# Reordering the threshold search inside the rounds of the second attention

### What is the reference?

```python
dots = jnp.einsum('bhid,bhjd->bhij', q, k) * QK_SCALE
dots = jnp.einsum('hg,bgij->bhij', W_pre_th, dots)
dots = jnp.where(causal[None, None], mask_value, dots)
top = jax.lax.top_k(dots, TOPK)[0]          # TOPK = 64
vk = top[..., -1:]
dots = jnp.where(dots < vk, mask_value, dots)
attn = jax.nn.softmax(dots, axis=-1)
attn = jnp.einsum('hg,bgij->bhij', W_post_th, attn)
out = jnp.einsum('bhij,bhjd->bhid', attn, v)
```

### What was edited?

VectorE masks pair i right behind the first piece of pair i+3, before its other pieces, and makes count 1 of pair i+2 behind the segment maxima of pair i. ScalarE makes count 0 of pair i+3 where count 2 of pair i+2 stood, and count 2 behind the staging copies. GpSimd computes `move0` (pair i+3) and then `move1` and `move2` (pair i+2), behind `start` and `finish`; `move1` stood ahead of `start`, and `move0` last. TensorE blends the second pieces of pair i+3 behind the first group of `back` rather than behind two, and the third pieces before `back` of the second unit. Waits are changed to the new order.

```diff
--- before.py
+++ after.py
@@ -1451,11 +1451,11 @@
                         nc.gpsimd.memset(ex[:], 0.0).then_inc(ex_zero, 1)
                         for i in range(-3, PR):
                             move3(i + 1)
-                            move1(i + 2)
                             start(i + 3)
                             finish(i + 1)
+                            move0(i + 3)
+                            move1(i + 2)
                             move2(i + 2)
-                            move0(i + 3)
 
                     @block.tensor
                     def _(pe):
@@ -1536,13 +1536,14 @@
                         blend(0, (0, 1))
                         for i in range(-3, PR + 1):
                             tiles = tiles_at(i)
-                            back(i - 1, 0, 0, 2)
+                            back(i - 1, 0, 0, 1)
                             blend(i + 3, (2, 3))
+                            back(i - 1, 0, 1, 2)
                             for tile in tiles[:1]:
                                 scores(*tile)
                             back(i - 1, 0, 2, 4)
+                            blend(i + 3, (4, 5))
                             back(i - 1, 1, 0, 1)
-                            blend(i + 3, (4, 5))
                             for tile in tiles[1:2]:
                                 scores(*tile)
                             back(i - 1, 1, 1, 4)
@@ -1574,12 +1575,13 @@
                             if j == 0:
                                 act.wait_ge(*((start_ready, p + 1) if k == 0 else (moved[k - 1], p - SOUGHT[0] + 1)))
                                 if k == 3:
-                                    act.wait_ge(seen0, sought(min(p + 1, PR - 1)) + 2)
+                                    act.wait_ge(seen2, sought(p) + 2)
                                 elif k == 2:
                                     at_least(act, seen3, sought(p - 1) + 2 if p - 1 in SOUGHT else 0)
-                                    act.wait_ge(seen0, sought(p) + 2)
+                                    act.wait_ge(seen0, sought(min(p + 1, PR - 1)) + 2)
                                 else:
-                                    at_least(act, seen2, sought(p - 1) + 2 if p - 1 in SOUGHT else 0)
+                                    at_least(act, seen3, sought(p - 2) + 2 if p - 2 in SOUGHT else 0)
+                                    at_least(act, seen2, sought(p - 2) + 2 if p - 2 in SOUGHT else 0)
                             else:
                                 act.wait_ge((seen0, None, seen2, seen3)[k], sought(p) + 1)
                             nc.scalar.activation(junk[:, 0:w], xs[:, p % 4, j, 0:w], ACT.Sign, scale=-1.0,
@@ -1649,14 +1651,14 @@
                             back(i - 1, 0, 2, 4)
                             count4(i + 1, 1)
                             back(i - 1, 1, 0, 1)
-                            count(i + 2, 2, 0)
+                            count(i + 3, 0, 0)
                             back(i - 1, 1, 1, 2)
-                            count(i + 2, 2, 1)
+                            count(i + 3, 0, 1)
                             back(i - 1, 1, 2, 4)
                             for tile in tiles[1:]:
                                 stage(*tile)
                             for j in range(2):
-                                count(i + 3, 0, j)
+                                count(i + 2, 2, j)
                             for j in range(2):
                                 exps(i + 1, j)
                         gather(G - 1)
@@ -1734,7 +1736,7 @@
                             dve.wait_ge(seen4, sought(p) + 2)
                             done()
                             for j in range(2):
-                                counted(p + 2, j)
+                                counted(p + 1, j)
                                 nc.vector.scalar_tensor_tensor(wk[:, j, 0:w], below[:, j, 0:w], BIG, xs[:, p % 4, j, 0:w],
                                                                ALU.mult, ALU.min).then_inc(masked, 1)
 
@@ -1789,14 +1791,16 @@
 
                         for i in range(-3, PR):
                             prepare(i + 3, 0, 1)
-                            count(i + 2)
-                            prepare(i + 3, 1, 3)
                             if i in SOUGHT:
                                 mask(i)
+                                prepare(i + 3, 1, 3)
                                 sift(i)
+                                count(i + 2)
                                 choose(i)
                                 keep(i, [kept[:, i, j:j + 1] for j in range(2)])
                                 continue
+                            prepare(i + 3, 1, 3)
+                            count(i + 2)
                             if i >= 0:
                                 if wide(i) >= TOPK:
                                     done()
```

### What did one profiled run look like?

The page is one execution under the profiler, slowest core; times in us unless marked ns, Lnnn a source line. Parts: engine busy times, 40 slices in busy tenths (PEclk is TensorE's granted clock), DMA queues, the critical chain, the costliest instruction groups (busy, mean ns, idle before and its releaser), DMA issues. The chain is left out here.

```text
span 2909.3 us, 55067 instructions
## 1 busy us (share of the span) xinstructions
PE 2094.2 (72%) x15932; PEld 1154.5 (40%) x15932; DVE 1973.8 (68%) x7867; ACT 1714.0 (59%) x3745; POOL 905.3 (31%) x3437
## 2 busy tenths in 40 slices
PE   2699968567777777776576998675677777677765
PEld 1333343334444444444342333423444444444453
DVE  4377724397888787879224774246988888887871
ACT  2267735237777777777222776252577877777751
POOL 1000000026665554535020000000466665454430
PEclk9899968557888788887786999695677988888887
DMA  2300012123333343431223000112233343343303
GB/s 76 94 1 0 0 35 91 43 69 84 94 105 110 96 119 104 120 98 39 77 80 76 1 0 13 48 70 64 71 88 95 108 121 107 104 114 109 91 5 106
DMA packets 182199, 212.90 MB, mean 73 GB/s; under 512 B 75496, under 2 KB 155512, under 8 KB 181112
## 3 DMA queue, kind: packets, MB, share of 16 engines
q1 hardware_dynamic: 181912, 209.56, 25.6%
HBM read 112.40 MB, written 96.99 MB: 72 GB/s over the span
## 5 line engine op out<-in xcount | busy, mean ns | idle before, releaser
L1511 PE MATMUL pc<-mix,ex 128*128 128x128 f32 (+2 forms) x2560 | 509.2, 342 | 444.1 <-ACT aT L1622 235.6
L1511 PEld LDWEIGHTS pc<-mix,ex 128*128 128x128 f32 (+2 forms) x2560 | 376.3, 217 | 685.6 <-DVE mix L1787 240.3
L1491 PE MATMUL pb<-dots,kron_pre 128*128 128x116 f32 (+40 forms) x784 | 382.2, 610 | 54.8 <-DMA dots<-dots_dram 54.2
L614 ACT ACTIVATE pt<-st 128x512 f32<-128x512 f32 x512 | 296.6, 601 | 163.4 <-PE st L542 157.0
L636 DVE TENSOR_REDUCE mx<-sm 128x1 f32<-128x1024 f32 x256 | 306.9, 1219 | 116.1 <-PE sm L527 105.6
L1585 ACT ACTIVATE junk<-xs,bound 128x212 bf16<-128x212 f32 (+44 forms) x416 | 336.7, 809 | 27.2 <-POOL bound L1386 26.5
L1622 ACT COPY aT<-pc 68x128 f32<-68x128 f32 (+4 forms) x704 | 233.6, 338 | 146.3 <-PE pc L1511 143.8
L1597 ACT ACTIVATE below<-xs,bound 128x212 bf16<-128x212 f32 (+25 forms) x208 | 168.4, 810 | 128.3 <-POOL bound L1386 106.8
L1747 DVE MAX8 seg<-wk 128x8 f32<-128x26 f32 (+61 forms) x1664 | 243.4, 223 | 0.0
L1710 DVE TENSOR_SCALAR_CACHE_REDUCE wk<-xs,bound 128x212 f32<-128x212 f32 (+25 forms) x208 | 170.2, 855 | 103.4 <-POOL bound L1386 102.9
L1567 ACT COPY dstage<-pa 128x72 f32<-128x72 f32 (+24 forms) x200 | 144.8, 726 | 154.0 <-PE pa L1472 152.6
(11 more groups left out here) (283 smaller groups left out, 3491.1 us busy)
## 6 DMA issues: line engine op xcount, KB each, us to landing
qT_dram<-qT SPq DMA_DIRECT2D x2, 4096.0 KB
qg<-qT_dram SPq DMA_DIRECT2D x64, 128.0 KB, 5.3
at_dram<-ostage SPq DMA_DIRECT2D x32, 256.0 KB, 6.1
mixed_out<-at_dram SPq DMA_DIRECT2D x16, 512.0 KB, 10.0
qsp<-qk_parts SPq DMA_DIRECT2D x6, 768.0 KB
ksp<-qk_parts SPq DMA_DIRECT2D x6, 768.0 KB
dots_dram<-dstage SPq DMA_DIRECT2D x16, 249.0 KB
dots_dram<-dstage SPq DMA_DIRECT2D x16, 241.0 KB
```

Of the source, the lines that this page charges most:

```text
L614: nc.scalar.activation(pt[:, kt, :], st[:, kt % 2, :], ACT.Exp).then_inc(st_free, 1)
L1491: mm = nc.tensor.matmul(pb[:, n % 2, 0:c1 - c0], kron_pre[:].rearrange("p h i -> p (h i)"), dots[:, t % 3, c0:c1], start=True, stop=not end)
L1511: mm = nc.tensor.matmul(pc[0:rows, b, m * P:(m + 1) * P], ex[:, p % 2, j, first_of[kb]:first_of[kb] + rows], mix[:, j, :], start=True, sto ...
```

### How long did it take before?

| what | before |
| --- | --- |
| time, median of 3 runs | 2893.06 us (2879.86 to 2919.1) |
| profiled execution, its own time | 2911.25 us |
| its span | 2909.3 us |
| TensorE, VectorE, ScalarE, GpSimd busy | 72%, 68%, 59%, 31% of the span |
| VectorE's count 1 (L1710): busy, idle before it | 170.2 us, 103.4 us, of which 102.9 us until GpSimd's bound (L1386) |
| ScalarE's count 4 (L1597): idle before it | 128.3 us, of which 106.8 us until GpSimd's bound (L1386) |

### What happened to the run time?

The kernel now needs 9.6% more time.

The changed kernel takes 3184.21 us (median of 4 runs, 3173.68 to 3184.92) against 2906.08 us for the kernel before, measured beside it: a ratio of 1.096, 95% interval 1.091 to 1.101. The change makes the kernel slower by 278 us. The profiled execution took 3184.92 us, with a span of 3183.2 us.

The account below looks back on a forecast made before the run. A ring of ScalarE's counts and GpSimd's moves was taken to bound the search rounds: about 80 us lost and 16 us won make 64 us more per batch, 128 us in all, from 2893 to 3020 us, range 2915 to 3110 us.

Parts of the forecast that it names:

- a ring: Search rounds: four counts on ScalarE and four moves on GpSimd each wait for the one before; 128 us slower in all.
- VectorE's wait before count 1: VectorE in the whole span: the new orders remove this wait of 103 us, its bound being computed a round earlier.
- Early rounds: Early search rounds: counts 6.3 us plus moves make 13.9 us against 10.4 us, 3.5 us longer.
- the line through the two sums: Rounds between early and late, in proportion from 3.5 us longer to 1.3 us shorter; rounds 12 to 46 lose about 80 us.
- Late rounds: Late search rounds: counts of 2.50 us plus 7.6 us of moves make 17.6 us against 18.9 us, 1.3 us shorter.
- the last 17 rounds: End of each batch's search rounds: they win about 16 us, leaving 64 us more per batch.
- The way to the other side: Steps overlap, rounds fall to their engines' work, VectorE's 103 us is saved: about 2800 us; faster by over 2%: chance 0.07.

### Why the prediction had the right cause and the wrong size

The prediction was 3020 us with a range of 2915 to 3110 us; the kernel takes 3184.21 us. Slower was right and so was the cause, but the loss is 278 us and not 128 us.

**The main cause: a ring.** The prediction said that the new orders string count 3, `move3`, count 4, count 0, `move0`, `move1`, count 2 and `move2` into one line in which nothing overlaps. The runs show it. The new order of ScalarE and GpSimd alone, on the kernel before, gives 3188.37 us, all of the loss. The changed kernel with `move1` merely computed ahead of `move0` gives 2961.08 us, 223 us of the 278 us back. The other half of the change, VectorE and TensorE alone, gives 2939.54 us, 42 us above the kernel before; TensorE's old order put back into the changed kernel gives 3199.24 us. In the profile ScalarE's wait for GpSimd's bound before counts 2 and 3 grew from 26.5 to 427.7 us. The Trainium skill, page "PSUM — Partial Sum Buffer", section "Engine vs sequencer instructions", calls the queues of ScalarE, VectorE and GpSimd strict FIFO; the trace agrees, as `move1` began only behind `move0` in every round taken apart, on average 1.51 to 1.71 us after it.

**What the change was worth where it helped.** The prediction said that VectorE's wait before count 1, about 103 us, would go, since its bound is computed a round earlier. It went (0.9 us until the bound), but not for this reason: the bound belongs to the same round as before, and VectorE now comes for it later. With the new orders of VectorE and TensorE alone the wait was already down to 10.6 us. It bought nothing: that run took 42 us more than the kernel before, and in the changed kernel VectorE waits 266.5 us instead of 16.8 us for TensorE before it writes the mixing matrix.

**Early rounds: right.** The sum was 13.9 us in a round of 356 keys; the round of that width (pair 21) took 13.75 us. Pairs 12 to 46 were to lose about 80 us per batch and lost 100.3 us in batch 2. That this is so close is in part luck: pairs 13 to 24 lost less per round than the line through the two sums gives (3.1 us against an estimated 3.8 us in their middle), the wider pairs more.

**Late rounds: the step that failed.** The prediction took a late ring for 17.6 us (four counts of 2.50 us and 7.6 us of moves) and a late round before for 18.9 us, so it let the last 17 rounds win 16 us. In pairs 51 to 60 (836 to 980 keys) the round took 20.19 us: counts 11.21 us where the sum had 10.0, moves 8.98 us where it had 7.6. The last 16 rounds of batch 2 lost 30.3 us. Of the 67 us per batch by which the loss was taken too small (64 us against 130.6 us), 46 us lie here and 20 us in pairs 12 to 46, there in the wider ones: pairs 38 to 50 grew from 15.39 to 18.88 us, where the line drawn between an early and a late round gives about 0.35 us at pair 44 (my estimate from 3.5 us longer at pair 21 and 1.3 us shorter at pair 56). Two terms of the ring were too small, and one reading mattered less:

- Count 0 was taken for a count like the others. A copy of TensorE's output stands between its two instructions, and TensorE isn't ready: 3.67 us against 2.56 us for count 4. With the copy behind count 0 the kernel took 3097.62 us, 87 us less, and the late round 18.19 us, 2.0 us less and only 0.6 us above the sum. Of the 2.0 us, 1.2 us are count 0, which fell to 2.49 us, the size the prediction gave it, and 0.8 us are `move1`, which then meets VectorE's masking less. Why TensorE is late there isn't shown: its order put back didn't shorten count 0.
- The moves were sized in one early round, and the estimate for the late rounds took them to be no longer. `move1` took 3.28 us late and 2.06 us early, because VectorE's longer masking holds GpSimd up in it: instructions of over 0.28 us make up 1.3 us beyond their usual 0.21 us late and 0.1 us early, most of it while VectorE masks. All four moves together hold 2.0 us of it late.
- The 18.9 us of a late round before came from the count of GpSimd's instructions in 100 us, and that stretch holds a round in which TensorE also weighs the values, of 23.8 us. Ordinary rounds of pairs 51 to 60 took 18.38 us. Over all rounds of these pairs the mean was 19.06 us before and 20.35 us after, so this reading costs the sum little.

Both terms could be read from the trace before. In the round of 916 keys from which the 2.50 us came, `move3` took 3.73 us (2671.34 to 2675.07 us) and not 2.39 us, and the copy, which then stood between the two instructions of count 2, waited 1.86 us for TensorE:

```profile
2675.07 1.06 ACT L1597 ACTIVATE below<-xs,bound 128x916 bf16<-128x916 f32 x1 [2.54 <-POOL bound L1386]
...
2680.77 0.59 ACT L1622 COPY aT<-pc 128x512 f32<-128x512 f32 x1 [1.86 <-PE pc L1511]
```

**The way to the other side.** The prediction named about 2800 us if the steps overlapped after all. They didn't: in the traced rounds each move starts when a count ends or, `move1`, right behind `move0`; count 2 and count 4 wait for GpSimd's bound, and count 0 stands behind count 4.

### What carries over to other kernels?

When the order of work on two in-order engines that answer each other is changed, write down the whole cycle through both queues, in queue order, and add up what stands in it; a step that overlapped before may stand in it afterwards, and a wait saved on a third engine bought nothing here. Put into the sum everything that stands between two steps of the cycle on the same engine, copies that wait for somebody else above all, and size it at both ends of the range. To open such a cycle, look also at what gets stuck behind the step that is moved: with `move1` ahead of `move0` the kernel took 2961.08 us, with `move1` two places earlier still 3091.07 us.

### What did the hardware show that I had not expected?

GpSimd's instructions on 128x2 elements, 0.2 us each, were mostly stretched to about 1 us when they met VectorE's `SCALAR_TENSOR_TENSOR` of a late round (the masking of the scores, or of the exponentials in `keep`, each of about 900 elements a row): 1.15 and 0.89 us beside one pair of masks of 2.10 us. Adding what each GpSimd instruction of over 0.28 us took beyond 0.21 us, from the first to the last `move0` of batch 2, gives 81 us before and 74 us after. Nearly all of it falls together with these two lines of VectorE, and the rest, about 1 us at most, with the mixing matrix. The amount hardly changed, but after the change the part of it that falls into the moves lies in the ring; how much of it GpSimd's idle time hid before isn't shown. The Trainium skill, page "SBUF — State Buffer", section "Who interferes with whom", says that a VectorE instruction with two inputs in SBUF contends with a GpSimd instruction that reads SBUF; the trace agrees, with 1.15 us instead of 0.2 us.

TensorE waited more, 686.5 us instead of 444.1 us before its mixing matmuls (L1511), and its granted clock was lower: in the table of stretches a mean of 0.76 of full speed at 59% busy in the early stretch after, where it had 0.78 at 72% busy before, 0.81 at 71% against 0.82 at 69% in the late one, and over the span 0.78 against 0.817. These are means of its two levels, 1.2 and 2.4 GHz. Its mixing matmuls took 366 ns on average against 342 ns before. How much of the loss goes to the lower clock, no run here isolates.
